# Second attention from raw x, one batch ahead of the other, and routing cut into ten pieces

### Which function is being tuned?

```python
def _layernorm(x, axis=-1, eps=1e-05):
    m = jnp.mean(x, axis=axis, keepdims=True)
    v = jnp.var(x, axis=axis, keepdims=True)
    return (x - m) / jnp.sqrt(v + eps)
...
x = x + _L0_xattn_ref(ctx_1024, _layernorm(x, axis=-1), ...)
x = x + _L0_ffn_ref(_layernorm(x, axis=-1), ...)
x = x + _L1_xattn_ref(_layernorm(x, axis=-1), ctx_1024, ...)
# _L1_xattn_ref
q = jnp.einsum('bsd,ed->bse', input_seq, Wq) + bq
k = jnp.einsum('btd,ed->bte', condition_seq, Wk) + bk
v = jnp.einsum('btd,ed->bte', condition_seq, Wv) + bv
attn = jax.nn.softmax(jnp.einsum('bse,bte->bst', q, k), axis=-1)
attended = jnp.einsum('bst,bte->bse', attn, v)
# _L1_ffn_ref, again on the normalized x: the routing, then
gate_vals = jax.nn.silu(jnp.einsum('th,eih->tei', tokens, gate_w))
up_vals = jnp.einsum('th,eih->tei', tokens, up_w)
expert_out = jnp.einsum('tei,ehi->teh', gate_vals * up_vals, down_w)
# the four chosen experts by their weights, and the shared expert
```

### Which lines change?

Second attention. Its scores come from the transposed raw x instead of the normalized one: the mean is taken out of the weight (`l1qc`), each row of scores is multiplied by the token's reciprocal deviation when it is read, and the constant part is added there (`c1` now in all 128 rows, not by a matmul). ScalarE's Exp takes the maximum as bias and returns the sums, in four instructions per batch. Batch 0 is transposed, scored and attended without waiting for batch 1, and goes on into the last stage first: the first half of chunk 0 stands ahead of batch 1's last transposes and of both routers.

Routing. The four pieces become ten; five for batch 0 stand ahead of the first product and one behind each of the next five, and batch 1 has one at each chunk from LEAD on. LEAD goes from 6 to 9 and CATCH_UP from 24 to 20. `hw` and `yT` get memory of their own.

First attention. From tile 2 on the three-row matmuls of constants come first in a bank, with their rows at partitions 0, 32 and 64, which two more DMAs fill. The products that make M alternate between the two halves of 64 rows.

Fewer matmuls of ones stand around the second attention: runs of 2, 3, 4, 3, 3 and 5 in place of 18, 4, 3, 15 and 4.

```diff
 CHS = CH + 1
-LEAD = 6
+LEAD = 9
 SECOND = 20
 BY_DVE = 29
-CATCH_UP = 24
+CATCH_UP = 20
 CUT = 8
 
-KEEP = {"start": 5, "context": 2, "softmax": 8, "search": 4, "ranks": 14, "norm2": 18, "zT": 4, "keys": 3, "norm3": 15}
-NHU, NHW = LEAD + 2, 3
+KEEP = {"start": 5, "context": 2, "softmax": 8, "search": 4, "ranks": 14, "x2": 2, "raw": 3, "exp1": 4, "keys": 3, "norm3": 5}
+NHU, NHW = LEAD + 3, 3
 EPS = 1e-5
...
+            sp.wait_ge(crow_ready, 16 * 3)
+            for k in (1, 2):
+                h0 = sum(HB[:k])
+                sp.dma_start(crow[32 * k:32 * k + 3, h0:h0 + HB[k], :, :], crow[0:3, h0:h0 + HB[k], :, :])\
+                  .then_inc(crow_moved, 16)
...
             for b in range(B):
                 pool.wait_ge(zhi_ready, b + 1)
+                pool.wait_ge(zT_ready, 8 + b)
                 r = slice(512 * b, 512 * b + 512)
                 g.tensor_tensor(z_lo[:, r], zT[:, r], z_hi[:, r].bitcast(F32), ALU.subtract).then_inc(zlo_ready, 1)
...
             load_table(ACT.Exp)
 
-
             for b in range(B):
                 zcopy(b, 2)
             for b in range(B):
                 act.wait_ge(p1s_ready, b + 1)
-                a.activation(p1[:, b], p1[:, b], ACT.Exp).then_inc(p1_ready, 1)
+                for t in range(TB):
+                    ins = a.activation(p1[:, b, t, :], p1[:, b, t, :], ACT.Exp, bias=sm4[:, b, 0, t:t + 1],
+                                       accum_out=sm4[:, b, 1, t:t + 1])
+                ins.then_inc(p1_ready, 1)
                 act.wait_ge(p1T_done, b + 1)
-                a.activation(p1T[:, b], bank(3 + 3 * b, 0, TB * P, J), ACT.Copy).then_inc(p1T_ready, 1)
+                a.activation(p1T[:, b], bank(5, 0, TB * P, J), ACT.Copy).then_inc(p1T_ready, 1)
 
             load_table(ACT.Sigmoid)
 
             def z_hi_copy(b):
-                a.activation(z_hi[:, 512 * b:512 * b + 512], bank(b), ACT.Copy).then_inc(zhi_ready, 1)
+                act.wait_ge(zT_done, 8 + b)
+                a.activation(z_hi[:, 512 * b:512 * b + 512], bank(6), ACT.Copy).then_inc(zhi_ready, 1)
+
+            def z_copy(b):
+                a.activation(zT[:, 512 * b:512 * b + 512], bank(6), ACT.Copy).then_inc(zT_ready, 1)
 
             def scores_copy(b):
                 act.wait_ge(rl_done, b + 1)
                 a.activation(sc[:, b], bank(7 - 2 * b, 0, TB * E1).rearrange("p (t e) -> p t e", t=TB), ACT.Sigmoid)\
                  .then_inc(sig_ready, 1)
 
-            zcopy(0, 3)
-            z_hi_copy(0)
-            zcopy(1, 3)
-            scores_copy(0)
-            z_hi_copy(1)
-            scores_copy(1)
+            for b in range(B):
+                z_hi_copy(b)
+                z_copy(b)
+                scores_copy(b)
+            load_table(ACT.Silu)
...
-                    r = slice(DH * h2, DH * h2 + DH)
-                    for c in range(3 * k, min(3 * k + 3, PAIRS)):
+                last = min(3 * k + 3, PAIRS) - 1
+                for c in range(3 * k, last + 1):
+                    for h2 in range(2):
+                        r = slice(DH * h2, DH * h2 + DH)
                         ins = mm(bank(3 + k if h2 == 0 else [6, 0, 1][k], BJ * (c - 3 * k), BJ), wqT[r, c, :],
                                  kT[r, c].rearrange("p b j -> p (b j)"), start=True, stop=True)
-                    ins.then_inc(m_done, 1)
+                        if c == last:
+                            ins.then_inc(m_done, 1)
 
             pe.wait_ge(ld["wv"], 16)
             pe.wait_ge(ks_read, 1)
...
+                def constants(k, first):
+
+                    nh, h0, at = HB[k], sum(HB[:k]), 32 * k if first else 0
+                    r = slice(at, at + 3)
+                    return mm(bank(k, 0, nh * J).rearrange("p (h j) -> p h j", h=nh), ones16[r, :],
+                              crow[r, h0:h0 + nh, b, :], start=first, stop=not first)
+
+                if i == 2:
+                    pe.wait_ge(crow_moved, 16 * 2)
+                if i >= 2:
+                    pe.wait_ge(sub_done, 2 * i - 1 if 0 in banks else 2 * i)
+                    for k in banks:
+                        constants(k, True)
                 for k in banks:
                     nh, h0 = HB[k], sum(HB[:k])
-                    if i > 0 and k != 1:
+                    if i == 1 and k != 1:
 
                         pe.wait_ge(sub_done, 2 * i - 1 if k == 0 else 2 * i)
                     cols = lambda m: m[:, b, h0:h0 + nh, :].rearrange("p h j -> p (h j)")
@@ -829,11 +860,11 @@
                     if i < 2:
                         mm(bank(k, 0, nh * J), zT[:, r], cols(M), start=True, stop=False)
                     else:
-                        mm(bank(k, 0, nh * J), zq_hi[:, r], cols(M_hi), start=True, stop=False)
+                        mm(bank(k, 0, nh * J), zq_hi[:, r], cols(M_hi), start=False, stop=False)
                         mm(bank(k, 0, nh * J), zq_hi[:, r], cols(M_lo), start=False, stop=False)
-                        mm(bank(k, 0, nh * J), zq_lo[:, r], cols(M_hi), start=False, stop=False)
-                    ins = mm(bank(k, 0, nh * J).rearrange("p (h j) -> p h j", h=nh), ones16[0:3, :],
-                             crow[:, h0:h0 + nh, b, :], start=False, stop=True)
+                        ins = mm(bank(k, 0, nh * J), zq_lo[:, r], cols(M_hi), start=False, stop=True)
+                    if i < 2:
+                        ins = constants(k, False)
...
+            pe.wait_ge(l1qc_ready, 1)
+            mm(bank(5, 0, BJ), l1qc[:], k1T[:], start=True, stop=True)
+            mm(bank(5, 256, BJ), bq_b[:], k1T[:], start=True, stop=True).then_inc(l1m_done, 1)
 
             logits(TB, T - 1, 4)
...
-            keep_clock(KEEP["norm2"], 7)
-
-            def bias_scores(b):
-
-                mm(bank(2 + 2 * b, 0, TB * J).rearrange("p (t j) -> p t j", t=TB), ones_row[:],
-                   c1[:, J * b:J * b + J].unsqueeze(1).broadcast_to([1, TB, J]), start=True, stop=False,
-                   skip_group_check=True)
-
-            bias_scores(0)
-            pe.wait_ge(x2_ready, B)
-            for b in range(B):
-                trans_half(b, b, 2 * T + 4 * b + 4)
-                if b == 0:
-                    bias_scores(1)
-                else:
-                    keep_clock(KEEP["zT"], 7)
+            keep_clock(KEEP["x2"], 6)
+
+            def turn_x2(b):
+                pe.wait_ge(x2_ready, b + 1)
+                for t in range(TB):
+                    ins = tr(bank(b, P * t, P), xs[:, TB * b + t, :], ident[:])
+                ins.then_inc(zT_done, 1)
+
+            def raw_scores(b):
                 pe.wait_ge(zT_ready, 6 + b)
                 for t in range(TB):
                     ins = mm(bank(2 + 2 * b, J * t, J), zT[:, P * (TB * b + t):P * (TB * b + t) + P],
-                             M1[:, J * b:J * b + J], start=False, stop=(t == TB - 1), skip_group_check=True)
+                             M1[:, J * b:J * b + J], start=True, stop=True)
                 ins.then_inc(s1_done, 1)
-            for b in range(B):
+
+            def turn_probs(b):
                 pe.wait_ge(p1_ready, b + 1)
                 for t in range(TB):
-                    ins = tr(bank(3 + 3 * b, P * t, P, J), p1[:, b, t, :], ident[:])
+                    ins = tr(bank(5, P * t, P, J), p1[:, b, t, :], ident[:])
                 ins.then_inc(p1T_done, 1)
-                if b == 0:
-                    keep_clock(KEEP["keys"], 7)
+
+            def attend_1(b):
                 pe.wait_ge(p1T_ready, b + 1)
                 for t in range(TB):
-                    ins = mm(bank(5 + 2 * b, P * t, P), p1T[:, b, P * t:P * t + P], v1[:, b, :], start=True, stop=True)
+                    ins = mm(bank(7 - 3 * b, P * t, P), p1T[:, b, P * t:P * t + P], v1[:, b, :], start=True, stop=True)
                 ins.then_inc(pv1_done, 1)
 
-
-            keep_clock(KEEP["norm3"], 2)
-            for b in range(B):
-                trans_half(b, b, 3 * T + 4 * b + 4)
-                if b == 0:
-                    keep_clock(KEEP["zT"], 2)
-            for b in range(B):
+            def router(b):
                 pe.wait_ge(zT_ready, 8 + b)
                 for t in range(TB):
                     q = TB * b + t
                     ins = mm(bank(7 - 2 * b, E1 * t, E1), zT[:, P * q:P * q + P], rwT, start=True, stop=True)
                 ins.then_inc(rl_done, 1)
-            pe.wait_ge(gate_split, 2)
-            pe.wait_ge(esel_ready, 3)
+
+            turn_x2(0)
+            keep_clock(KEEP["raw"], 6)
+            raw_scores(0)
+            turn_x2(1)
+            raw_scores(1)
+            keep_clock(KEEP["exp1"], 6)
+            turn_probs(0)
+            keep_clock(KEEP["keys"], 6)
+            attend_1(0)
+            turn_probs(1)
+            keep_clock(KEEP["keys"], 6)
+            attend_1(1)
+            keep_clock(KEEP["norm3"], 6)
+            trans_half(0, 6, 2 * T + 4)
...
             def gate_up(n):
                 b, c = divmod(n, CHS)
-                if n < 2:
```

(167 more changed lines are left out.)

### What does the profiler show before the change?

One profiled execution on the slowest core, in us unless ns is written; L12 is line 12 of the kernel. 1 busy time (PEld: TensorE's weight loads), 2 busy tenths in 40 slices (PEclk: granted clock), 3 DMA queues, 4 the chain that ended last, 5 costly groups with the idle time before them and its releaser, 6 DMA issues. The chain is left out here.

```text
span 264.7 us, 4559 instructions
## 1 busy us (share of the span) xinstructions
PE 238.7 (90%) x1648; PEld 173.1 (65%) x1648; DVE 189.1 (71%) x570; ACT 114.6 (43%) x210; POOL 107.7 (41%) x118
## 2 busy tenths in 40 slices
PE   4899999999997667999899998896999889999984
PEld 1684677777894223567799856384776567777763
DVE  1798888777975887970544576869699984475674
ACT  2048564644634610154733305272554345545550
POOL 6151779667941001119500030330255355575620
PEclk9999999999999999999999999999999999999999
DMA  6708090000009600000000000000000000001001
GB/s 187 237 17 282 0 339 0 0 2 2 0 2 348 287 2 0 2 0 2 1 2 0 2 0 2 1 0 0 2 0 1 1 0 2 0 0 40 2 0 40
DMA packets 5342, 11.98 MB, mean 45 GB/s; under 512 B 559, under 2 KB 4169, under 8 KB 4681
## 3 DMA queue, kind: packets, MB, share of 16 engines
q1 hardware_dynamic: 5029, 10.65, 11.5%
q10 hardware_dynamic: 292, 1.05, 1.1%
HBM read 11.16 MB, written 0.52 MB: 44 GB/s over the span
## 5 line engine op out<-in xcount | busy, mean ns | idle before, releaser
L528 POOL TENSOR_TENSOR hw_lo<-region,hw_hi 128x512 fp32r<-128x512 f32 x29 | 37.2, 1296 | 40.4 <-ACT hw_hi L713 40.4
L722 ACT ACTIVATE region<-ps 128x512 f32<-128x512 f32 x34 | 20.3, 599 | 35.1 <-PE ps L1063 28.5
L1498 DVE TENSOR_TENSOR region<-region,ps 128x512 f32<-128x512 f32 x32 | 21.5, 685 | 17.7 <-PE ps L1087 9.8
L735 PE MATMUL ps<-ones 128*128 128x512 bf16 x113 | 29.0, 394 | 3.1 <-POOL ones L416 3.1
L1485 DVE TENSOR_TENSOR region<-region,ps 128x512 f32<-128x512 f32 x34 | 23.0, 681 | 1.4 <-PE ps L1063 1.3
L713 ACT ACTIVATE hw_hi<-region 128x512 fp32r<-128x512 f32 x34 | 20.7, 624 | 6.8 <-DVE region L1498 5.5
L865 PE MATMUL ps<-U,region 128*128 128x128 f32 x160 | 19.9, 279 | 0.2 <-ACT region L601 0.2
L480 POOL TENSOR_TENSOR region<-region,rc 128x1024 f32<-128x1024 f32 x8 | 15.4, 1919 | 9.9 <-DVE rc L1249 9.8
L865 PEld LDWEIGHTS ps<-U,region 128*128 128x128 f32 x160 | 18.5, 192 | 1.3 <-issue 0.4
L735 PEld LDWEIGHTS ps<-ones 128*128 128x128 bf16 x113 | 10.4, 100 | 12.5 <-POOL ones L416 3.1
L1098 PE MATMUL ps<-hw_hi,dn_lo 128*128 128x512 f32 x34 | 18.2, 537 | 0.0
(11 more groups left out here) (256 smaller groups left out, 580.1 us busy)
## 6 DMA issues: line engine op xcount, KB each, us to landing
w1s<-in_w_dram SPq DMA_DIRECT2D x1, 2048.0 KB, 8.4
w2s<-in_w_dram SPq DMA_DIRECT2D x1, 2048.0 KB, 12.9
dn<-in_down_dram SPq DMA_DIRECT2D x1, 1088.0 KB, 7.1
gs<-in_gate_dram SPq DMA_DIRECT2D x1, 1088.0 KB, 5.0
us<-in_up_dram SPq DMA_DIRECT2D x1, 1088.0 KB, 7.4
wk<-in_w_kv_dram ACTq DMA_DIRECT2D x1, 512.0 KB, 4.6
wqT<-in_wq_t_dram SPq DMA_DIRECT2D x1, 512.0 KB, 8.3
xs<-in_x_dram ACTq DMA_DIRECT2D x1, 512.0 KB, 7.0
```

Of the source, the lines that this page charges most:

```text
L528: g.tensor_tensor(hw_lo[:, n % 3, :], hidden(n), hw_hi[:, n % 3, :].bitcast(F32), ALU.subtract)\
L722: a.activation(sg[:, n % 2, :], bank(n % 2), ACT.Silu).then_inc(sg_ready, 1)
L735: mm(bank(b), ones16[:], ones16[:].unsqueeze(1).broadcast_to([P, 4, P]), start=True, stop=True)
L1498: v.tensor_tensor(hw[:, m % NHW, :], hu[:, n % NHU, :], bank(4 + m % 2), ALU.mult).then_inc(hw_ready, 1)
```

### How fast was the old version?

| what | value |
|---|---|
| median of 3 runs (range) | 266.68 us (266.44 to 266.70) |
| the profiled execution: its time, its span | 266.47 us, 264.7 us |
| granted TensorE clock, mean over the span | 1.0 (2.4 GHz) |
| busy: TensorE matmul, VectorE, ScalarE, GpSimd | 238.7, 189.1, 114.6, 107.7 us |
| 40 to 60 us (first attention): TensorE, VectorE busy | 20.00, 15.57 us |
| 150 to 180 us (second attention, start of the last stage): TensorE, VectorE | 27.07, 22.12 us |
| 180 to 220 us (last stage, routing): TensorE, VectorE | 36.00, 34.20 us |
| 220 to 240 us (last stage): TensorE, VectorE | 20.00, 12.07 us |

### Faster or slower?

Change in run time: +0.47%.

The changed kernel takes 268.49 us in the median of 13 executions (266.59 to 271.50); the kernel before took 266.39 us in 13 executions beside them (266.02 to 266.70). The ratio is 1.0047, with a 95% interval of 1.0026 to 1.0069. The change is a small loss, and between those eleven the time varies by 3.1 us, where it varied by 0.7 us before. The profiled execution took 266.89 us, with a span of 265.1 us.

What follows compares the result with a forecast made beforehand. TensorE is full from the last stage's second half, so gains must come from its earlier start and fewer stalls in its first half, besides the first attention: 3.7 + 1.5 + 1 + 0.8 = 7 us, so 259.7 us, between 256.8 and 263.0.

Steps and rivals of the forecast that it cites:

- Ten pieces were to let the products through: Last stage, behind chunk 6: ten pieces over ten chunks and longer lead save 1.5 us of 4.4 us of waits.
- the sign of the forecast: Whole kernel: faster 0.92, within 0.2% 0.03, slower 0.05.
- the rival that I named: Second attention's gaps: fewer matmuls of ones halve the granted clock, last stage begins slow; near 268 us; slower had 0.05.
- The first gate matmul was to start 6 us earlier: Start of last stage: raw x and batch 0 not waiting for batch 1 move it from 174.25 to near 168.3 us.
- 3.7 us were to be left at chunk 6: Last stage: chunk 6's up product, at 186.82 us before, starts 3.7 us earlier; not all 6 us is kept.
- The first Silu: Start of last stage: at 176.04 us before, behind batch 1's router scores and a table load, moves by only about 1 us.
- The constants on separate rows and the alternating halves were to give 1.8 us: First attention, TensorE full: 1 us from overlapping constants (8.3 us in 24 matmuls), 0.8 us from alternating halves.

### Why was the prediction wrong?

The main cause of the measured outcome: batch 1's ten routing pieces, which begin in the same chunk as the first multiplication by a routing weight, fall into step with GpSimd's subtractions of low parts, and VectorE's operations wait for them, 0.7 to 1.1 us in each of nine chunks. Moved two chunks later (with the weights due three chunks later), the same ten pieces took 261.46 us, 0.9810 of the time of the kernel before, instead of 268.49 us and 1.0047: 6.3 us less, of which the later weights alone make 0.8 us, within the noise. With the subtractions of 11 chunks cut to a sixteenth, and the pieces left alone, the kernel took 261.78 us (0.9805).

- **Ten pieces were to let the products through and to save 1.5 us of the 4.4 us that TensorE waited for VectorE.** This is the step that failed, and with it the sign of the forecast. It put nothing down for the waits of the pieces themselves, though the profile before has four operations stretched to the end of a subtraction (0.94 us for a sum of 128x16 values that lasts 0.19 us when GpSimd rests, 1.36 us for an operation on 128x64 whose neighbour lasts 0.23 us). After the change nine are stretched, the chunks from 15 to 18 take about 3.0 us each (gate products at 199.22, 202.32, 205.10, 208.12 and 211.35 us) instead of 2.30 us, and TensorE waits 2.0 us for products and 2.8 us for the weights. From chunk 6 to the last down product the changed kernel takes 4.3 us more than the kernel before, where 1.5 us less was forecast. The step's direction holds only in the other phase: on the kernel before, the ten pieces alone, begun two chunks later, brought 2.9 us.
- **How the phase comes about.** In the first two weighed chunks there are no down products yet, and a chunk lasts 1.6 us on TensorE (gate products at 187.94 and 189.55 us), in which VectorE has two products of 0.69 us to do. A piece there makes the next weight product late. ScalarE's copy then follows the late product at once (between 194 and 215 us the idle time in front of it is put down to that product at every copy but one), GpSimd's subtraction follows the copy, and it runs when VectorE comes to the next piece, which makes the next product late again. That the place of the pieces decides is shown, by moving all ten later in one kernel (5.5 us less than with the later weights alone) and earlier in the other (5.2 us more); the steps between are read from the timelines. The place is not all of it: begun in the same chunk, but in pairs with a chunk free between them, the pieces had four stretched operations instead of nine and cost 4.4 us less.
- **The clock was the rival that I named, at near 268 us, as the strongest way to a slower kernel.** It is real and the smaller part, so that the time came out near its 268 us is chance. The granted clock of the changed kernel by short stretches of TensorE (us, busy time, granted clock):

```profile
167.50:168.00 0.50, 0.00 (x0) 1.00 0.00 0
168.00:168.50 0.50, 0.00 (x0) 0.65 0.00 0
168.50:169.00 0.50, 0.41 (x2) 0.50 0.00 0
...
172.00:173.00 1.00, 1.00 (x9) 1.00 0.00 0
...
175.00:176.00 1.00, 1.00 (x3) 0.50 0.00 0
```

  It falls to 0.50, which is 1.2 GHz, while TensorE waits for batch 1's normalized rows, after a stretch in which it was busy 0.77 us of 2 us (162 to 164 us) and 1.22 us of 2 us (164 to 166 us), comes back, and falls again behind the next gap, until 178 us. With 26 more matmuls of ones in these gaps it stayed at 1.00 there, and the kernel took 266.19 us, 0.9973 of the kernel before instead of 1.0047: 2.0 us less. With the pieces in pairs the same matmuls brought 2.2 us (263.37 to 261.66 us, 0.9881 to 0.9798). Of 113 matmuls of ones 89 were left, and TensorE was busy 22.48 us from 150 to 180 us where it had been busy 27.07 us.
- **The first gate matmul was to start 6 us earlier, by the raw x and the split of the batches.** That was right: it starts 8.9 us earlier, 3.3 us of which come from the stages ahead, 5.7 us from the second attention itself (from batch 0's add to it 17.0 us instead of 22.7 us).
- **Of this, 3.7 us were to be left at chunk 6.** That was too much. The up product of chunk 6 starts 4.0 us earlier, but 3.3 us of that were gained before the second attention, so 0.7 us are left. The first Silu was 1.7 us earlier where I had said about 1 us, and the rest went in part to the slow clock: with it kept up by the added matmuls of ones, chunk 6 stood 1.7 us earlier still, and 2.4 us would be left. Where the last 1.3 us went is not traced.
- **The constants on separate rows and the alternating halves were to give 1.8 us.** The direction was right and the size too small: 3.3 us up to the search's end. The scores of tiles 2 to 7 (first to last matmul of high parts) took 32.5 us instead of 35.4 us, 2.9 us less. The first scores came 0.4 us earlier, of which 0.1 us was left at tile 2, and the last 0.3 us were gained between the scores and the search. No run takes the two edits apart.

### What carries over to other kernels?

Before work is spread over a pipelined loop, look for operations in the trace that last much longer than their neighbours of the same shape, and see what GpSimd does between their start and end: cutting the work into more pieces offers it more such meetings, or none, depending on the phase of the loop. Try the place of the pieces, from the chunks that have all their products on and not in the filling of the pipeline, before the number of pieces is judged; here two chunks were worth 5.5 and 5.2 us of 266. And when a gap is shortened by an earlier start, follow the matmuls that held the clock in it: the gap that remains may be a new one in another place.

### What did the runs show of the hardware?

What was held and what was not: while GpSimd subtracted two SBUF operands, VectorE's operations with two SBUF inputs (0.29 us, held to 1.16 to 1.34 us), the casts of 128x128 values (0.23 us, held to 1.28 us) and a scalar operation on 128x4 values (0.17 us, held to 0.90 us) waited, whereas the products with one input in PSUM (0.68 us), the reductions (0.29 us) and the maxima (0.64 us for eight) kept their times. The held time is in the record of the waiting operation as its duration, not as idle time, so that VectorE looked busy (18.42 of 20 us) while it waited.

Three-row matmuls that came last in a bank, on the same rows as the products before them, put the next product off by 0.30 us for one of 462 columns (45.86 to 46.16 us in the kernel before); first in the bank and on separate rows, two of them together took 0.30 us up to the first product (43.75 to 44.05 us). The six tiles from tile 2 on took 35.4 us before and 32.5 us after, about 0.5 us a tile less, but no run changes these matmuls alone, and none separates their order from their rows. All 24 kept their mean of 347 ns, and their busy time, in which overlap counts once, fell from 8.3 us to 6.1 us:

```profile
L844 PE MATMUL ps<-crow,ones 3*128 3x462 bf16 (+1 forms) x24 | 6.1, 347 | 0.0
```

Exp with a sum beside it is two instructions for each call, 0.35 and 0.19 us; four calls for a batch took 1.5 us (153.36 to 154.85 us), where one on the whole batch took 0.46 us in the kernel before.
